# A fused Mamba-2 mixer and six-layer MLP in one kernel: second MLP products of three layers from rounded parts, f32 products in 64-column halves

## The edit

The second MLP products of layers 2, 3 and 4 are made of three fp32r products instead of one f32 product. For them VectorE rounds W2 in two halves and `h` in four pairs of tiles and forms the rests of `h`, and GpSimd forms the rests of W2; the rests take the place of `w2raw` and `h`, and `bc_hi` and `bc_lo` now share memory with `xtok`. The other f32 products (`output_rows` and the second products of layers 0, 1 and 5) are issued as two products of 64 stationary columns. VectorE adds the two halves of the squares, and TensorE sums the one half that is left, ahead of the last `output_rows` in its order. The last four tiles of the last layer are taken by token half, the second token half into the tile `pt`, and the last sums follow by half. All places of the two tables are other ones, and so are the single places.

```diff
+SPLIT = (2, 3, 4)
...
-        bc_hi = sb("bc_hi", [P, KD, 3 * P], F32R)
-        bc_lo = sb("bc_lo", [P, KD, 3 * P], F32R)
...
+        with nc.sbuf_tensor("bc_hi", [P, KD, 3 * P], F32R) as bc_hi, \
+                nc.sbuf_tensor("bc_lo", [P, KD, 3 * P], F32R) as bc_lo:
+            pass
         xtok = sb("xtok", [P, GROUP, E, T, P])
...
-        w2raw = sb("w2raw", [P, 2, KH, DM])
-        h = sb("h", [P, KH, TOK])
+        with nc.sbuf_tensor("w2raw", [P, 2, KH, DM], F32) as w2raw:
+            pass
+        w2lo = sb("w2lo", [P, 2, KH, DM], F32R)
+        w2hi = sb("w2hi", [P, KH, DM], F32R)
+        with nc.sbuf_tensor("h", [P, KH, TOK], F32) as h:
+            pass
+        hlo = sb("hlo", [P, KH, TOK], F32R)
+        hhi = sb("hhi", [P, KH, TOK], F32R)
...
+            def w2_lo(l, i):
+                m = w2part[i]
+                pool.wait_ge(w2_hi_done[i], SPLIT.index(l) + 1)
+                pool.tensor_tensor(w2lo[:, l % 2, m], w2raw[:, l % 2, m], w2hi[:, m].bitcast(F32),
+                                   ALU.subtract).then_inc(w2_split[i], 1)
...
+            width = [P]
+
+            def product(dst, lhs, rhs, start, stop):
+
+                for lo in range(0, P, width[0]):
+                    cs = slice(lo, lo + width[0])
+                    last = pe.matmul(dst[cs], lhs[:, cs], rhs, start=start, stop=stop, skip_group_check=True)
+                return last
...
             def outputs(q):
 
+                width[0] = HD
...
-                        last = pe.matmul(po[:, t * DM:(t + 1) * DM], yg[:, q % 3, e, t * P:(t + 1) * P],
-                                         oraw[:, q % OB, e, 0:DM], start=(q == e == t == 0),
-                                         stop=(q == NQ - 1 and e == E - 1), skip_group_check=True)
...
+            def hidden_product(dst, l, j, t, start):
+
+                ts = slice(t * P, (t + 1) * P)
+                if l not in SPLIT:
+                    return product(dst, h[:, j, ts], w2raw[:, l % 2, j, :], start, j == KH - 1)
+                width[0] = P
+                w_lo = w2lo[:, l % 2, j, :]
+                pe.matmul(dst, hhi[:, j, ts], w2hi[:, j], start=start, stop=False, skip_group_check=True)
+                pe.matmul(dst, hhi[:, j, ts], w_lo, start=False, stop=False, skip_group_check=True)
+                return pe.matmul(dst, hlo[:, j, ts], w2hi[:, j], start=False, stop=(j == KH - 1),
+                                 skip_group_check=True)
+
             def second(l, i):
                 if i == 0:
                     pe.wait_ge(w2_in[l % 2], 16 * (l // 2 + 1))
                     if l:
                         pe.wait_ge(norm_done, T * l)
+                if l in SPLIT:
+                    n = SPLIT.index(l)
+                    if i % 2 == 0:
+                        pe.wait_ge(w2_split[i // 2], n + 1)
+                    pe.wait_ge(h_split, KH // 2 * n + i + 1)
+                if l == NL - 1 and i == len(duo) - 1:
+                    pe.wait_ge(gelu_done, KH * NL)
+                    pe.wait_ge(xtok_done, NQ)
+                    for t in range(T):
+                        dst = pf[:, 0:DM] if t == 0 else pt[:, 0:DM]
+                        for j in duo[i]:
+                            last = hidden_product(dst, l, j, t, t == 1 and j == duo[i][0])
+                        last.then_inc(second_done, 1)
+                    return
                 for j in duo[i]:
                     pe.wait_ge(gelu_done, KH * l + j + 1)
                     for t in range(T):
-
-                        last = pe.matmul(pf[:, t * DM:(t + 1) * DM], h[:, j, t * P:(t + 1) * P],
-                                         w2raw[:, l % 2, j, :], start=(j == t == 0), stop=(j == KH - 1),
-                                         skip_group_check=True)
+                        last = hidden_product(pf[:, t * DM:(t + 1) * DM], l, j, t, j == t == 0)
...
-                pe.wait_ge(sq_added, NQ)
+                width[0] = P
+                pe.wait_ge(folded, 1)
                 for t in range(T):
-                    for e in range(E):
-                        last = pe.matmul(pz[:, t:t + 1], sqacc[:, e, t * P:(t + 1) * P], ones[:, 0:1],
-                                         start=(e == 0), stop=(e == E - 1))
+                    last = pe.matmul(pz[:, t:t + 1], sqacc[:, 0, t * P:(t + 1) * P], ones[:, 0:1],
+                                     start=True, stop=True)
...
-                    if l == NL - 1:
-                        mean_squares()
...
+                if at == ONCE_AT["mean_squares"]:
+                    mean_squares()
...
+            def w2_hi(l, i):
+                m = w2part[i]
+                n = SPLIT.index(l)
+                dve.wait_ge(w2_in[l % 2], 16 * (l // 2 + 1))
+                if n:
+                    dve.wait_ge(second_done, KH * SPLIT[n - 1] + KH // 2 * (i + 1))
+                dve.tensor_copy(w2hi[:, m], w2raw[:, l % 2, m]).then_inc(w2_hi_done[i], 1)
+
+            def h_hi(l, i):
+                m = slice(2 * i, 2 * i + 2)
+                n = SPLIT.index(l)
+                dve.wait_ge(gelu_done, KH * l + 2 * i + 2)
+                if n:
+                    dve.wait_ge(second_done, KH * SPLIT[n - 1] + 2 * i + 2)
+                dve.tensor_copy(hhi[:, m], h[:, m]).then_inc(h_hi_done, 1)
+
+            def h_lo(l, i):
+                m = slice(2 * i, 2 * i + 2)
+                dve.wait_ge(h_hi_done, KH // 2 * SPLIT.index(l) + i + 1)
+                dve.tensor_tensor(hlo[:, m], h[:, m], hhi[:, m].bitcast(F32),
+                                  ALU.subtract).then_inc(h_split, 1)
...
+            def fold_squares():
+                dve.wait_ge(sq_added, NQ)
+                dve.tensor_tensor(sqacc[:, 0], sqacc[:, 0], sqacc[:, 1], ALU.add).then_inc(folded, 1)
...
+            dve.wait_ge(part_done, T)
+            dve.wait_ge(second_done, KH * NL - 1)
+            dve.tensor_tensor(hid[:, 0, :], pf[:, 0:DM], u[:, 0, :], ALU.add).then_inc(rows_done, 1)
+            dve.tensor_tensor(u[:, 1, :], pf[:, DM:], u[:, 1, :], ALU.add).then_inc(part_done, 1)
+            dve.wait_ge(part_done, T + 1)
             dve.wait_ge(second_done, KH * NL)
-            for t in range(T):
-                dve.wait_ge(part_done, t + 1)
-                dve.tensor_tensor(hid[:, t, :], pf[:, t * DM:(t + 1) * DM], u[:, t, :],
-                                  ALU.add).then_inc(rows_done, 1)
+            dve.tensor_tensor(hid[:, 1, :], pt[:, 0:DM], u[:, 1, :], ALU.add).then_inc(rows_done, 1)
```

More of the change, by code:

```diff
@@ L76 @@
-    "load_w": [None, None, None, 2, 5, 7, 10, 9, 15, 24, 34, 41, 44, 45, 46, 51],
-    "load_o": [17, 21, 19, 25, 13, 28, 42, 37, 33, 36, 48, 49, 55, 60, 62, 64],
+    "outputs": [41, 42, 50, 51, 55, 57, 62, 63, 104, 105, 109, 112, 114, 118, 123, 126],
+    "output_rows": [45, 53, 54, 56, 58, 61, 82, 100, 110, 111, 113, 117, 120, 122, 128, 132],
+    "tokens": [9, 13, 29, 31, 44, 47, 52, 59, 74, 83, 86, 94, 99, 103, 107, 115],
+    "project_x": [1, 4, 10, 15, 20, 24, 30, 34, 65, 68, 72, 76, 81, 88, 91, 98],
@@ new lines @@
+    "project_z": [2, 8, 11, 16, 23, 28, 33, 35, 64, 69, 73, 80, 84, 87, 92, 95],
+    "product_g": [37, None, None, None, None, None, None, None, 97, None, None, None, None, None, None, None],
+    "conv0": [1, 2, 9, 13, 19, 23, 32, 35, 72, 73, 78, 84, 91, 96, 98, 106],
+    "silu_z": [4, 6, 10, 14, 25, 31, 34, 36, 69, 74, 80, 85, 90, 93, 99, 103],
+    "silu_x": [3, 7, 27, 28, 29, 37, 52, 54, 75, 83, 86, 89, 101, 102, 112, 113],
+    "decays0": [17, 20, 43, 45, 50, 55, 59, 62, 65, 81, 109, 114, 119, 121, 126, 130],
@@ new lines @@
+    "decays1": [18, 21, 44, 47, 51, 56, 61, 63, 67, 82, 110, 118, 120, 123, 127, 131],
+    "square": [48, 53, 58, 60, 66, 77, 108, 115, 117, 122, 124, 129, 133, 134, 136, 138],
+    "scale_o": [26, 30, 35, 41, 43, 46, 64, 74, 77, 78, 85, 88, 94, 97, 102, 106],
+    "copy_tokens": [5, 12, 30, 40, 46, 49, 57, 64, 87, 88, 94, 100, 107, 111, 116, 128],
+    "finish": [37, 46, 50, 53, 57, 59, 66, 70, 114, 117, 121, 125, 130, 132, 135, 138],
+    "w_hi": [None, None, 1, 6, 10, 13, 17, 22, 28, 54, 69, 75, 84, 88, 93, 96],
@@ new lines @@
+    "taps": [2, 4, 11, 14, 15, 20, 26, 29, 74, 77, 86, 89, 95, 100, 102, 108],
+    "mask_rows": [9, 10, 28, 29, 31, 37, 42, 45, 48, 54, 79, 83, 87, 89, 95, 96],
+    "times_g0": [30, 34, 40, 47, 49, 55, 60, 62, 105, 109, 115, 119, 122, 126, 131, 136],
+    "times_g1": [32, 35, 41, 48, 52, 56, 61, 63, 107, 111, 116, 120, 123, 128, 134, 137],
+    "add_squares": [34, 38, 49, 51, 57, 72, 84, 91, 93, 98, 99, 101, 104, 105, 107, 108],
+    "w_lo0": [None, None, 1, 5, 8, 14, 17, 21, 33, 44, 52, 59, 62, 67, 70, 73],
@@ L78 @@
+    "w_lo1": [None, None, 3, 6, 13, 15, 18, 22, 39, 47, 56, 60, 63, 68, 71, 76],
+    "load_srow": [None, None, 17, 16, 21, 26, 27, 31, 32, 38, 45, 40, 57, 58, 59, 60],
+    "load_w": [None, None, None, 3, 6, 8, 10, 13, 12, 29, 36, 34, 42, 44, 47, 48],
+    "load_o": [19, 22, 20, 18, 28, 30, 35, 51, 46, 37, 50, 52, 56, 61, 64, 63],
 }
 ONCE_AT = {
```

(91 more changed lines are left out.)

## The program it belongs to

```python
x = hidden                                  # (8, 256, 256)
xn = layernorm(x)
# mixer: 64 heads of 64, state 128, chunks of 128 tokens
z, xbc, dt = split(xn @ W_in)               # 4096 | 4096 + 128 + 128 | 64
xbc = silu(causal_conv(xbc, taps=4) + conv_b)
y = ssd_scan(x_heads, softplus(dt + dt_bias), A, Bm, Cm) + D * x_heads
yg = y * silu(z)
attn = (yg * rsqrt(mean(yg * yg) + eps) * norm_w) @ W_out
# MLP: six blocks, hidden size 1024
for i in range(6):
    h = gelu(v @ W1[i].T + B1[i])
    v = h @ W2[i].T + B2[i] + v
    if i < 5: v = layernorm(v) * LN_G[i] + LN_B[i]
out = x + attn + v                          # v starts as xn
```

## The kernel as it stood

| | |
|---|---|
| time, median of 2 runs | 207.35 us (206.8 to 207.91) |
| the profiled execution | 207.11 us, span 205.3 us (cores 201.4 to 205.3) |
| busy, PE / DVE / ACT / POOL | 195.7 (95%) / 151.9 (74%) / 164.0 (80%) / 152.9 (74%) us |
| busy PE from 100 to 120 us and from 140 to 160 us | 18.26 and 17.89 of 20 us |
| mean granted TensorE clock | 0.999, that is 2.4 GHz |
| L666, second MLP products | x192, 44.0 us busy |
| L615, products with W_out | x128, 30.2 us busy |
| L441, rest of half a W1 layer (128x1024) on POOL | x10, mean 2462 ns |
| HBM traffic | 179 GB/s over the span |

### Profiler output for the unedited kernel

How to read it: one execution, slowest core, us unless ns; L and a number is a source line. 1 busy time by engine, 2 the same in 40 slices (tenths; PEclk the granted TensorE clock), 3 DMA queues, 4 the chain that set the end, 5 groups by cost and what they waited for, 6 DMA issues and landing times.

```text
span 205.3 us, 3926 instructions; the slowest of 8 cores (201.4 to 205.3 us)
## 1 busy us (share of the span) xinstructions
PE 195.7 (95%) x1384; PEld 174.1 (85%) x1384; DVE 151.9 (74%) x291; ACT 164.0 (80%) x325; POOL 152.9 (74%) x146
## 2 busy tenths in 40 slices
PE   7899999999999999999997999997899999999993
PEld 6699899998999878788996898996898878798882
DVE  2667899964899997899764377946499999915503
ACT  2488666699978999999997999369489999989600
POOL 2219378869998689785996799959990979795481
PEclk9999999999999999999999999999999999999999
DMA  5999999469699999849989967086291158400001
GB/s 87 300 336 226 185 302 334 156 160 259 214 288 231 234 227 235 239 129 293 195 194 187 285 194 235 13 179 251 57 335 71 41 175 195 133 0 3 0 2 51
DMA packets 13172, 37.12 MB, mean 181 GB/s; under 512 B 1312, under 2 KB 2528, under 8 KB 12384
## 3 DMA queue, kind: packets, MB, share of 16 engines
q1 hardware_dynamic: 13152, 36.86, 66.0%
HBM read 36.53 MB, written 0.33 MB: 179 GB/s over the span
## 4 chain that ended last, share of the span: by engine, by line
PE 34%; POOL 21%; DMA 14%; DVE 12%; ACT 12%; issue 6%; SPq 1%; DVEq 0%; POOLq 0%
DMA srow<-cs_rows 9%; PE po L615 8%; POOL wlo L435 7%; PE pf L666 7%; PE pxy L602 5%; PE ph L147 5%; DVE xt L932 4%; POOL w1lo L441 4%; DMA lrow<-ln_rows 3%; ACT dec L805 3%; ACT dec L807 2%; PE pxy L147 2%; PE ph L646 2%; POOL res L491 2%; DMA hid<-hidden 2%
## 5 line engine op out<-in xcount | busy, mean ns | idle before, releaser
L435 POOL TENSOR_TENSOR wlo<-wraw,whi 128x512 fp32r<-128x512 f32 x32 | 42.0, 1327 | 17.0 <-DVE whi L923 16.9
L932 DVE SCALAR_TENSOR_TENSOR xt<-pxy,par,xt 128x255 f32<-128x255 f32 (+2 forms) x96 | 38.6, 471 | 7.6 <-ACT xt L774 7.6
L666 PE MATMUL pf<-w2raw,h 128*128 128x256 f32 x192 | 44.0, 380 | 0.0
L666 PEld LDWEIGHTS pf<-w2raw,h 128*128 128x128 f32 x192 | 35.5, 190 | 4.3
L950 DVE TENSOR_TENSOR dec<-dec,pz 128x768 f32<-128x768 f32 x32 | 29.4, 945 | 8.2 <-ACT dec L807 8.1
L805 ACT ACTIVATE dec<-srow,tokpar 128x256 f32<-128x256 f32 x64 | 31.9, 498 | 1.5 <-POOL dec L456 1.5
L615 PE MATMUL po<-oraw,yg 128*128 128x256 f32 x128 | 30.2, 381 | 0.0
L923 DVE CAST whi<-wraw 128x1024 fp32r<-128x1024 f32 x16 | 17.0, 1063 | 13.3 <-DMA wraw<-w_xz 11.8
L615 PEld LDWEIGHTS po<-oraw,yg 128*128 128x128 f32 x128 | 23.3, 190 | 3.3 <-issue 0.5
L147 PE MATMUL ph<-fhi,w1hi 128*128 128x256 f32 x80 | 23.7, 297 | 2.3 <-POOL w1lo L441 2.0
L441 POOL TENSOR_TENSOR w1lo<-w1raw,w1hi 128x1024 fp32r<-128x1024 f32 x10 | 24.6, 2462 | 1.3 <-DVE w1hi L929 1.3
(11 more groups left out here) (122 smaller groups left out, 477.0 us busy)
## 6 DMA issues: line engine op xcount, KB each, us to landing
wraw<-w_xz SPq DMA_DIRECT2D x16, 512.0 KB, 8.7
srow<-cs_rows SPq DMA_DIRECT2D x16, 512.0 KB, 7.7
w2raw<-w SPq DMA_DIRECT2D x6, 1024.0 KB, 10.7
w1raw<-w SPq DMA_DIRECT2D x10, 512.0 KB, 7.8
oraw<-w_out SPq DMA_DIRECT2D x16, 257.0 KB, 6.8
lrow<-ln_rows SPq DMA_DIRECT2D x5, 384.0 KB, 8.2
w1raw<-w SPq DMA_DIRECT2D x3, 256.0 KB, 5.7
dec<-w_bcdt SPq DMA_DIRECT2D x1, 384.0 KB, 7.0
```

The lines of the kernel that those rows point to most:

```text
L435: pool.tensor_tensor(wlo[:, q % 2, part], wraw[:, q % 3, part], whi[:, q % 2, part].bitcast(F32), ALU.subtract).then_inc(w_split, 1)
L666: last = pe.matmul(pf[:, t * DM:(t + 1) * DM], h[:, j, t * P:(t + 1) * P], w2raw[:, l % 2, j, :], start=(j == t == 0), stop=(j == KH - 1), ...
L932: return dve.scalar_tensor_tensor(dst[:, k:TOK], src[:, 0:TOK - k], par[:, p0 + TAPS - 1 - k:p0 + TAPS - k], dst[:, k:TOK], ALU.mult, ALU.add)
```

## On the chip

| | before | changed |
|---|---|---|
| time, median | 207.38 us (206.8 to 208.42) | 226.07 us (225.2 to 227.58) |
| ratio, 95% interval | 1 | 1.09 (1.0871 to 1.093) |
| span of the profiled core | 205.3 us | 224.1 us |
| PE busy / idle in the span | 195.7 / 9.6 us | 200.9 / 23.2 us |
| DVE busy | 151.9 us | 191.6 us |

What follows compares the result with a forecast made beforehand. TensorE, busy 95% of the span, was taken as the bound. From 207.35 us: 3.4 saved on products, 1 lost to 64-column halves, 1.0 saved at the end, 1 of new waits, giving 204.95; predicted 204.9 us, range 201.0 to 209.5.

Steps and rivals of the forecast that it cites:

- 1 us of new waits: TensorE, layers 2 to 4: waiting for the new chain of gelu, rounding, rest and product, taken as 1 us.
- the room on VectorE: VectorE going from 152 to 172 us busy with the new work, and so staying below TensorE.
- 20 us forecast: VectorE's added casts and subtractions: 6 casts of 1024 columns, 12 casts and 12 subtractions of 512, about 20 us.
- a saving was forecast: TensorE, layers 2 to 4: 48 f32 products, 20.7 us, become 144 fp32r products, 17.3 us, saving 3.4 us.
- 15 us to GpSimd: GpSimd's 6 added subtractions at 2.46 us, 15 us, taking it to 168 us, below TensorE.
- the 1 us set aside for them: f32 products of 64 stationary columns: 0 to 3 us lost over 112 products, taken as 1 us.
- The forecast's remark: Scans: part of the 0.03 us may be the shape change before and after, met less often in the new order.
- the 1 us forecast for the end: Kernel's end: half the squares' products, started earlier, save 0.6 us; one add fewer saves 0.4 us.
- The rival path named by the forecast: VectorE and GpSimd deliver weight rests late, TensorE waits 5 us more, halves cost 3 us: about 211 us; slower by over 2%, 0.09.

## Afterwards

### Why the prediction was wrong

**The main cause.** Rounding W2 and h and forming their rests costs 20.8 us, where the forecast set 1 us of new waits against it. With this work cut to 8 columns of each tile, on VectorE and GpSimd, and everything else as in the changed kernel, it took 205.3 us instead of 226.1; with no layer split 206.4 us, 0.9979 of the kernel before (0.994 to 1.0018). VectorE went from 151.9 to 191.6 us busy and delivered late to TensorE, and not rests alone: TensorE waited 4.6 us for normalised rows, 4.8 us ahead of the products with the rests of h, and 4.0 us for the decays of the scans, where all its waits put down to VectorE came to 0.7 us before. Between the changed kernel's trace and that of the cut one, spans of 224.1 and 203.5 us, TensorE idled 13.7 us more and was busy 6.9 us more.

**The step that failed** is the room on VectorE. The forecast held TensorE for the bound because it was 95% busy, put VectorE at 172 us and GpSimd at 168, both below TensorE, and from that set 1 us for new waits. The count of VectorE's new instructions was right, their price was not: 20 us forecast, 38.9 measured (21.0 for the rests of h, 9.2 for its rounding, 8.7 for the rounding of W2). In place of the 1 us of waits TensorE idled 13.6 us longer than before, and its busy time grew 5.2 us where a saving was forecast. After the change VectorE has 34% of the chain that ended last, where it had 12%.

**Why the price was wrong.** VectorE's roundings and subtractions, with all operands in SBUF, are held up by GpSimd's work, and their recorded time holds that wait. With GpSimd idle a rounding of 1024 columns and a subtraction of 512 took 0.69 us each; with GpSimd adding 512 columns all the time each took 1.63 to 1.64. The one rounding that started just ahead of GpSimd took 0.69 us, and it was GpSimd's addition that got longer, 1.77 us instead of 1.26. At the free price the new work is an estimated 17.3 us: six roundings of 1024 columns and twelve subtractions at 0.69 are 12.4, and twelve roundings of 512 at the shortest seen, 0.41, are 4.9. By this estimate the other 21.6 us of the 38.9 are holding. The forecast's 20 us came from a mean of 1.06 us for the rounding of the weights, whose shortest and median records were 0.68 and 0.69 us; so it held some of this wait already, but not the new waits that more work on both engines makes. The gating, which has one operand in PSUM, isn't touched: its sixteen records are 690 to 692 ns in both kernels. The Trainium skill, SBUF — State Buffer, section "Who interferes with whom", says that VectorE and GpSimd share a port pair, that a copy in a two-port mode or an operation with two SBUF inputs contends with GpSimd's, and that the second to issue is blocked until the first has ended. The runs agree nearly: 0.69 against 1.63 us are 0.94 us of waiting, and GpSimd's addition had 1.09 us left when VectorE's instruction started. The Trainium skill, VectorE: DVE Perf Modes, section "The perf-mode tier table", gives f32 copies in SBUF twice the rate of f32 tensor_tensor; the 0.69 us for a rounding (a tensor_copy here) of 1024 columns and for a subtraction of 512 agree.

**The two engines are not two rooms.** The forecast added 20 us to VectorE and 15 us to GpSimd as if each filled only its own slack. When only GpSimd's 15 us were cut, VectorE's new work fell from 38.9 to 26.6 us without a change of its own, and the time from 226.1 to 212.6 us (two executions, no interval). So about 13.5 of the 20.8 us hang on GpSimd's part, and with it on what it does to VectorE; how much is its own lateness and how much the holding isn't separated.

**The clock.** It was full before, and no term was set aside for it. In a stretch of 3.52 us without a product the granted clock fell to 0.50, that is 1.2 GHz, and stayed there from 88 to 93 us, and fp32r products started 0.21 us apart instead of 0.12. The cores' mean clock was 0.969 to 0.983 in the profiled execution, and 1.000 in those of the kernel with no split and of the one with its work cut short. A mean of 0.970 on the profiled core over its 224.1 us is an estimated 6.7 us lost, some of it in the stretches without a product. That most of the 6.9 us of longer busy time is the clock is argued from this; no run separates it.

**What held.** The prices of the products were right: 0.12 us for each fp32r product at full clock, 0.431 for an f32 one, and the new products take the 0.36 us forecast for three. In time this saving is small: 206.44 us with no split against 205.28 with the split's work cut short, where 3.4 were forecast, though the short instructions left some cost in VectorE. The 64-column halves cost nothing, so the 1 us set aside for them wasn't there: eight products took 3.45 us in halves between two scans, and 3.65 us at full width in the same place, where the shape changes before and behind them. The forecast's remark that part of the scans' higher price may be this change of shape is borne out by it. But it counted 112 products in halves, where the kernel issues only 28 so, and at full width again the kernel took 1.0998 of before (1.0899 to 1.1098), no different from the 1.09 with the halves. At the end the squares' products took 0.50 us instead of 0.95, and one add instead of two follows the last product; but order, halves, squares and last sums together showed no measurable gain (0.9979, 0.994 to 1.0018), so the 1 us forecast for the end isn't confirmed. The rival path named by the forecast, fuller feeders that deliver the rests of the weights late (5 us of waits, 211 us in all), was right in that TensorE waits for its feeders, and wrong in what for: for the rests of the weights it waited 1.8 us, less than the 4.1 us before, and the new waits are for VectorE's other results and the rests of h. The new places are not to blame by themselves: without the split they ran as fast as the old ones.

**Open.** The split's arithmetic in the old order took 259.3 us, with the new stages placed by hand and the cores' granted clocks at 0.82 to 0.95; how much of that is placing and how much the clock isn't known. With VectorE's new work alone cut short and GpSimd's kept, the kernel wasn't run.

### What to carry to other kernels

Price new VectorE work from the shortest record of its form and then ask how often GpSimd is under way beside it: the mean of a group whose minimum and maximum lie far apart, as 681 and 2867 ns of the weights' rounding did before the change, holds another engine's time. Work given to both engines is to be added up as nearly one load where both read SBUF, not set against each one's slack: side by side, one VectorE instruction of 0.69 us and one GpSimd addition of 1.26 us took 1.67 us a pair. A saving of 3.4 us on the busiest engine isn't worth 36 instructions on its feeders when these are 74% full already, and a stall of that engine can be paid twice, in the wait and in the slower clock behind it.

### What the runs showed of the hardware

- VectorE roundings (f32 to fp32r, 1024 columns) and subtractions (512 columns, two SBUF inputs) took 0.69 us alone and 1.63 to 1.64 us in the eleven records that started while one of GpSimd's additions was under way.
- GpSimd is held as well: its additions of 512 columns took 1.59 us beside VectorE's instructions and 1.26 us after these had ended.
- An f32 product split into two of 64 stationary columns costs what the whole costs without a change of shape, 0.431 us. Between two scans of 64 columns eight products took 3.45 us in halves and 3.65 us whole.
